# Attention: three lifts on ScalarE scaled to one bit, one mask operation for them, and two lays ahead of the second copy of turned probabilities

## The chip, the cores and the metric

The kernel runs on one core of one Trainium2 chip. The metric is the device time of one execution in microseconds, the median of three runs. The core has TensorE (matmuls, PE in the profile, with its weight loads as PEld), VectorE (DVE), ScalarE (ACT), GpSimd (POOL) and SyncE (SP, which issues DMAs). Each works through its own instructions in order, and they meet at semaphores.

## The reference, cut to what matters

The kernel is a decoder of two layers on an input of 2 x 1024 x 256. The change is in the attention of the second layer, which adds to each score a position term read from a table at a place that the scores themselves decide:

```
def _cope(q, sim, pos_emb):
    G = jax.nn.sigmoid(sim)
    P = jnp.flip(jnp.cumsum(jnp.flip(G, axis=-1), axis=-1), axis=-1)
    P = jnp.minimum(P, T_MAX - 1)
    P_floor = jnp.floor(P)
    P_ceil_i = jnp.ceil(P).astype(jnp.int32)
    P_floor_i = P_floor.astype(jnp.int32)
    E = jnp.einsum('bnc,ct->bnt', q, pos_emb)
    E_ceil = jnp.take_along_axis(E, P_ceil_i, axis=-1)
    E_floor = jnp.take_along_axis(E, P_floor_i, axis=-1)
    w = P - P_floor
    return w * E_ceil + (1.0 - w) * E_floor
...
sim = jnp.einsum('bid,bjd->bij', q, k) * scale
sim = sim + _cope(q, sim, pos_emb)
attn = jax.nn.softmax(sim, axis=-1)
out = jnp.einsum('bij,bjd->bid', attn, v)
```

There are 32 pairs of batch and head, 1024 queries and keys each, and 64 table entries (knots).

## The kernel before, in words

The attention works in **units** of four tiles of 128 queries (`UT = 4`). There are two units to a head, 32 to a pass of 16 heads, and two passes: 64 units. The loop body of unit n does two things at once. It finishes unit n (scores, softmax, product with v), and it *encodes* unit n+1: it finds the position term for its first 256 keys. Where the running sum of gates has not reached the last knot within 256 keys, further blocks of keys are encoded by code that is entered on a flag (`extra_blocks`); few units need it.

**VectorE** is programmed by `encode`. Four scans make the positions, `floors16` holds their whole part (0 to 63) as 16-bit integers. The table lookup is a tree over the six bits of the floor, from level 5 down to level 0. At a level, the lower half of each window is laid into `routed` by ScalarE (`lay`), and VectorE overwrites it with the upper half where a mask is not zero (`copy_predicated`, here called the **pick** of that level). The mask of level L is bit L of the floor at the window's start plus an offset: the **lift** adds the offset (`lifted[:, L-1] = start + h-1-r`, with h = 2 to the L), and `bit` then ANDs with `1 << L`. Level 0 uses `odd` and needs no lift. Lifts of levels 5, 4 and 3 are made by VectorE (L1552); those of levels 2 and 1 by ScalarE (`lift_by_scalar`, L1451), as h activations each, one for every offset r. Pick L needs lay L, and lay L needs pick L+1, since both write into the two halves of `routed` by turns.

Between these steps, at four places (`between(t)`), VectorE makes the logits of tile t of unit n (`logits_of`, L1693), which waits for the scores of that tile; and once the output of unit n-1 (`finish`, L1702). After pick 0 come two products, four more scans and `slants` (L1594), which TensorE needs for the next unit's first tile.

`Chain` (`link`) orders VectorE against itself: `link(x)` issues x and waits until it is complete, `link.tick(x)` only counts it, and `link.sync()` waits for all counted.

**ScalarE** is programmed by a list for unit n: lays (L1462), lifts (L1451), the four exponentials (`exponential`, L1467), four copies of turned probabilities out of PSUM (`turned`, L1474), the next table and the gates.

**TensorE** does for tile t+1 `attend` (five matmuls of 128x512, after the logits of tile t have freed the banks) and `take_slants` (L1326, then one more 128x512 matmul, which completes the scores), then `apply` of tile t-1 (probabilities times v, L1349, which needs `turned_out` of that tile), and `turn` of tile t (L1337, transposes of the exponentials). With the third tile come the table and gate scores of unit n+2. At the end of the body stand `attend(n+1, 0)`, `apply` of tile 2, `turn` of tile 3, then the wait for `slants`, `take_slants(n+1, 0)` and `apply` of tile 3. All orders are written out by hand; nothing is scheduled by a planner.

Of the kernel before, what the change touches and what calls it, by code (L numbers as in the profile page):

```python
# [22 lines left out]
ALU = mybir.AluOpType  # L23
# [24 lines left out]
WB = 256  # L48
# [988 lines left out]
LIFTED_BY_SCALAR = 2  # L1037
# [6 lines left out]
def build_attention(nc, a, keep, scratch):  # L1044
    with ExitStack() as ctx:
# [75 lines left out]
        def flat(ap):  # L1121
            return ap.rearrange("p j t -> p (j t)")
# [126 lines left out]
        def _(pe):  # L1249
# [117 lines left out]
            with pe.Fori(0, passes) as i:  # L1367
                for n in range(count):
# [3 lines left out]
                    for t in range(UT - 1):  # L1372
                        attend(n, t + 1, n * UT + t + 1)
                        take_slants(n, t + 1)
                        if t:
                            apply(n, t - 1)
                        if t == UT - 2:
# [9 lines left out]
                        turn(n, t)  # L1387
# [11 lines left out]
        def _(act):  # L1399
# [45 lines left out]
            def lift_by_scalar(g, level):  # L1445
                if level == LIFTED_BY_SCALAR:
                    act.wait_ge(sig["floors16"], g + 1)
                h = 1 << level
                starts, windows = window_starts(level)
                for r in range(h):  # L1450
                    last = nc.scalar.activation(windows[:, :, r, :], starts[:, :, r, :], ACT.Copy, bias=float(h - 1 - r))  # L1451
# [40 lines left out]
            with act.Fori(0, passes) as i:  # L1492
                for n in range(count):
                    m = n + 1
                    lay(m, n, 5)
                    lift_by_scalar(n, 2)
                    lift_by_scalar(n, 1)
                    exponential(n, 0)
                    lay(m, n, 4)
                    turned(n, 0)  # L1500
                    exponential(n, 1)
                    lay(m, n, 3)
                    lay(m, n, 2)
                    exponential(n, 2)
                    turned(n, 1)
                    lay(m, n, 1)
# [11 lines left out]
        def _(dve):  # L1518
# [3 lines left out]
            def encode(m, g, made, between=lambda t: None, finish_last=lambda: None):  # L1522
# [5 lines left out]
                for t in range(UT):  # L1528
                    scan = nc.vector.tensor_tensor_scan(posn[:, :, t], gates[:, 0, t, :], caps, OFFSET, ALU.add,  # L1529
                                                        ALU.min)  # L1530
                    if t < UT - 1:
# [12 lines left out]
                link.tick(nc.vector.tensor_tensor(steps16[:, 1:WB, :], floors16[:, 1:WB, :], floors16[:, 0:WB - 1, :],  # L1544
                                                  ALU.subtract))

                def lift(level):
                    if level <= LIFTED_BY_SCALAR:
                        dve.wait_ge(sig["lifted"], g * LIFTED_BY_SCALAR + LIFTED_BY_SCALAR + 1 - level)
                        return  # L1550
# [4 lines left out]
                def bit(level):  # L1555
                    link.sync()
                    link(nc.vector.tensor_scalar(lifted[:, level - 1], lifted[:, level - 1], 1 << level, None,  # L1557
                                                 ALU.bitwise_and))

                for level in reversed(range(LEVELS)):  # L1560
                    if level:
                        lift(level)
                    if level == 3:
                        dve.wait_ge(sig["counted"], g + 1)
                        nc.vector.tensor_reduce(flags[:, 1:2], bank[0:1, 7, 0:UT], AX.X, ALU.max).then_inc(
                            sig["flag"], 1)
                        finish_last()
                    elif level == 2:
                        between(2)
                    elif level == 1:  # L1570
                        link.tick(nc.vector.tensor_scalar(
                            flat(frac[:]).bitcast(I32), flat(posn[:]).bitcast(I32), FRACTION_BITS, OFFSET_BITS,
                            ALU.bitwise_and, ALU.bitwise_or))
                        link.tick(nc.vector.tensor_scalar(odd[:], floors16[:], 1, None, ALU.bitwise_and))
                    elif level == 0:
                        between(3)
                        link.sync()
                    if level:
                        bit(level)
                    if level == 4:  # L1580
                        between(1)
                    dve.wait_ge(sig["laid"], g * LEVELS + LEVELS - level)
                    out, _, upper = halves(level, slope_rows)
                    nc.vector.copy_predicated(out, mask_of(level), upper).then_inc(sig["picked"], 1)  # L1584

# [489 lines left out]
```

## Time and profile before

| what | value |
|---|---|
| median of 3 runs | 3651.32 us (3650.96 to 3659.38) |
| profiled execution | 3647.76 us, span 3646.0 us |
| TensorE busy over the span | 2813.8 us (77%) |
| VectorE | 2481.1 us (68%) |
| ScalarE | 1642.6 us (45%) |
| GpSimd | 222.8 us (6%) |
| mean granted TensorE clock | 0.858 |

The shares are means over stages with different limits. The attention with the change lies between about 1101 and 2997 us of the span; what the change does is to be read there. Times in the rows below are microseconds from the start of the span unless marked ns. A granted clock of 1.00 is 2.4 GHz and one of 0.50 is 1.2 GHz.

### The profile page before, as it was taken

To read this page: it belongs to the slowest core of one execution; us is meant where nothing else is said; L and a number is where in the kernel's file an instruction comes from. 1 tells how busy PE (TensorE), PEld (TensorE's weight loads), DVE (VectorE), ACT (ScalarE), POOL (GpSimd) and SP (SyncE) were. 2 spreads that over 40 slices of the span, in tenths; PEclk is the share of its full clock that TensorE was granted. 3 is DMA by queue.
4 is the path that set the end of the run, shared out by engine and by line. 5 is a ranking of instruction groups with operands and counts; after the bars stand their busy time and mean duration, and the time that the engine had idled before them with its cause. 6 is when DMAs were issued, how large, how long until landed. Compare 5 with 4: busy or idle time off the path is not lost. (4 is left out here: it accounts for less than half of the span.)

```text
span 3646.0 us, 46590 instructions
## 1 busy us (share of the span) xinstructions
PE 2813.8 (77%) x17664; PEld 2097.1 (58%) x17664; DVE 2481.1 (68%) x4204; ACT 1642.6 (45%) x2294; POOL 222.8 (6%) x137
## 2 busy tenths in 40 slices
PE   4667667766846978877999799999978576887888
PEld 3456555545634656655666566666646355666666
DVE  3544454445348999999999799999999882323222
ACT  1222212222216757755777577777757461111111
POOL 0000000000010000100010000100101000000000
PEclk8788778878878889978988888888889787998999
DMA  3011101110132212211221212212212123131111
GB/s 109 18 34 52 52 6 46 52 48 7 49 86 39 42 22 42 41 23 22 42 41 24 41 24 42 41 23 42 41 23 41 21 42 88 41 79 45 41 41 44
DMA packets 301621, 151.29 MB, mean 41 GB/s; under 512 B 204643, under 2 KB 293094, under 8 KB 301030
## 3 DMA queue, kind: packets, MB, share of 16 engines
q1 hardware_dynamic: 301286, 147.39, 17.6%
q8 instruction: 140, 2.29, 0.3%
q14 instruction: 195, 1.60, 0.1%
HBM read 101.23 MB, written 46.14 MB: 40 GB/s over the span
## 5 line engine op out<-in xcount | busy, mean ns | idle before, releaser
L1256 PE MATMUL banks_at<-at_k,at_q 128*128 128x512 bf16 (+2 forms) x3126 | 620.0, 335 | 89.7 <-DVE at_minus_top L1693 87.4
L1349 PEld LDWEIGHTS banks_at<-at_v,at_probs_t 128*128 128x128 f32 x4096 | 510.0, 202 | 149.7 <-ACT at_probs_t L1474 95.4
L1349 PE MATMUL banks_at<-at_v,at_probs_t 128*128 128x64 f32 x4096 | 534.2, 287 | 12.1 <-DVE at_out L1702 6.9
L1462 ACT COPY at_routed<-at_routed 128x1024 f32<-128x1024 f32 x325 | 339.6, 1045 | 243.1 <-DVE at_routed L1584 243.1
L1256 PEld LDWEIGHTS banks_at<-at_k,at_q 128*128 128x128 bf16 x3126 | 247.5, 103 | 302.1 <-DVE at_minus_top L1693 117.3
L1584 DVE COPY_PREDICATED at_routed<-at_lifted,at_routed 128x1024 f32<-128x1024 int16 x260 | 342.8, 1318 | 21.5 <-ACT at_routed L1462 14.5
L1326 PE MATMUL banks_at<-at_slants,keep_ident 128*128 128x256 f32 x514 | 280.4, 635 | 91.5 <-DVE at_slants L1594 91.5
L1474 ACT COPY at_probs_t<-banks_at 128x1024 f32<-128x1024 f32 x256 | 257.0, 1004 | 145.9 <-PE banks_at L1337 145.9
L1693 DVE CUSTOM_DVE_ANT_0 at_logits<-banks_at,at_cope 128x1024 f32<-128x1024 f32 x256 | 311.3, 1216 | 2.2
L1467 ACT ACTIVATE at_logits<-at_logits,at_minus_top 128x1024 f32<-128x1024 f32 x256 | 293.6, 1147 | 4.6 <-DVE at_minus_top L1693 0.7
L1337 PE MATMUL banks_at<-keep_ident,at_logits 128*128 128x128 f32 x2048 | 290.8, 289 | 0.0
L1337 PEld LDWEIGHTS banks_at<-keep_ident,at_logits 128*128 128x128 f32 x2048 | 262.6, 156 | 33.9 <-issue 28.7
L1236 POOL MEMSET at_cope<- 128x3072 f32 x65 | 173.2, 2664 | 1699.8 <-DVE at_minus_top L1693 1623.1
L1451 ACT ACTIVATE at_lifted<-at_floors 128x256 int16<-128x256 int16 (+1 forms) x390 | 154.4, 474 | 95.0 <-DVE at_floors L1539 95.0
L1326 PEld LDWEIGHTS banks_at<-at_slants,keep_ident 128*128 128x128 f32 x514 | 110.7, 225 | 148.7 <-DVE at_slants L1594 107.3
L1529 DVE TENSOR_TENSOR_SCAN at_posn<-at_gates,at_cap 128x256 f32<-128x256 f32 x260 | 158.3, 673 | 42.2 <-DVEq L1177 19.1
L1591 DVE TENSOR_TENSOR_SCAN at_cope<-at_one,at_slopes,at_passed 128x256 f32<-128x256 f32 x260 | 174.1, 732 | 2.3
L1557 DVE TENSOR_SCALAR at_lifted<-at_lifted 128x1024 int16<-128x1024 int16 x325 | 138.0, 425 | 6.7
L148 POOL TENSOR_TENSOR l_rstd<-l_veps,keep_minus_half 128x2 f32<-128x2 f32 x50 | 34.6, 691 | 1682.8 <-DVE l_veps L138 1682.8
L1552 DVE TENSOR_TENSOR at_lifted<-at_floors,at_lifts 128x1024 int16<-128x1024 int16 x195 | 132.8, 681 | 0.0
L1462 ACT COPY at_routed<-at_slopes 128x1024 f32<-128x1024 f32 x65 | 67.9, 1045 | 121.9 <-DVEq L1597 98.8
L160 PE MATMUL banks_l<-keep_ident,l_h 128*128 128x128 f32 x168 | 33.0, 329 | 103.0 <-DVE l_h L141 103.0
(286 smaller groups left out, 4300.2 us busy)
## 6 DMA issues: line engine op xcount, KB each, us to landing
at_k<-scratch_k SPq DMA_DIRECT2D x36, 384.0 KB, 5.1
scratch_q<-l_q SPq DMA_DIRECT2D x16, 768.0 KB, 5.8
scratch_k<-l_k SPq DMA_DIRECT2D x16, 768.0 KB, 5.3
l_w<-in_L_ffn_w SPq DMA_DIRECT2D x16, 704.0 KB, 4.9
at_q<-scratch_q SPq DMA_DIRECT2D x72, 128.0 KB, 3.2
at_q<-scratch_q SPq DMA_DIRECT2D x36, 256.0 KB, 4.0
at_k<-scratch_k SPq DMA_DIRECT2D x36, 256.0 KB, 5.8
at_v<-scratch_v SPq DMA_DIRECT2D x36, 256.0 KB, 6.0
```

The lines of the kernel that those rows point to most:

```text
L1236: nc.gpsimd.memset(cope[:, m % 2, :, WB:S], 0.0).then_inc(sig["filled"], 1)
L1256: last = nc.tensor.matmul(out, q[:, slot, tile, query_part, :], keys(key_part), start=(step == 0), stop=(step == len(PRODUCTS) - 1))
L1326: nc.tensor.matmul(bank[:, 2, 0:WB], ident[:], slants[:, m % 2, :, t], start=False, stop=False)
L1337: last = nc.tensor.transpose(bank[:, 4 + m // 4, (m % 4) * P:(m % 4 + 1) * P], logits[:, done % 2, m * P:(m + 1) * P], ident[:])
L1349: last = nc.tensor.matmul(bank[:, 6, t * DH:(t + 1) * DH], probs_t[:, done % 2, m * P:(m + 1) * P], v[:, slot, m, :], start=(m == 0), stop ...
L1462: nc.scalar.copy(out, lower).then_inc(sig["laid"], 1)
L1467: nc.scalar.activation(logits[:, done % 2, :], logits[:, done % 2, :], ACT.Exp, scale=-1.0, bias=minus_top[:, n % 2, t:t + 1], accum_out=t ...
L1474: nc.scalar.copy(probs_t[:, done % 2, :], bank[:, 4:6, :].rearrange("p n c -> p (n c)")).then_inc(sig["turned_out"], 1)
L1529: scan = nc.vector.tensor_tensor_scan(posn[:, :, t], gates[:, 0, t, :], caps, OFFSET, ALU.add, ALU.min)
L1584: nc.vector.copy_predicated(out, mask_of(level), upper).then_inc(sig["picked"], 1)
L1591: link.tick(nc.vector.tensor_tensor_scan(cope[:, m % 2, t, 0:WB], ones, passed[:, :, t], slope_rows[:, KNOTS - 1, t:t + 1], ALU.mult, ALU. ...
L1693: nc.vector.tensor_tensor_reduce(logits[:, done % 2, :], bank[:, 2:4, :].rearrange("p n c -> p (n c)"), cope[:, n % 2, t, :], -1.0, 3.0e38 ...
```

## The change

`LIFTED_BY_SCALAR` goes from 2 to 3: ScalarE also makes the lift of level 3, in eight activations of 128 elements a partition. It scales each lift, level 3 by 1, level 2 by 2 and level 1 by 4, so that the wanted bit is bit 3 in all three. One VectorE AND over 3072 elements a partition then makes the three masks, in place of three over 1024. On VectorE the lift of level 4 moves ahead of the AND and pick of level 5, and `steps16` behind the lift of level 5. On ScalarE the lifts are spread out (level 3 before the first exponential, level 2 after it, level 1 after lay 4), the first copy of turned probabilities moves from behind lay 4 to behind lay 3, the second from ahead of lay 1 to behind it. On TensorE the turn of tile 2 moves ahead of the table and gate scores.

```diff
-LIFTED_BY_SCALAR = 2
+LIFTED_BY_SCALAR = 3
...
                         if t:
                             apply(n, t - 1)
+                        turn(n, t)
                         if t == UT - 2:
...
                             gate_scores(n + 2, n)
-                        turn(n, t)
...
-                h = 1 << level
+                h, scale = 1 << level, float(1 << LIFTED_BY_SCALAR - level)
                 starts, windows = window_starts(level)
                 for r in range(h):
-                    last = nc.scalar.activation(windows[:, :, r, :], starts[:, :, r, :], ACT.Copy, bias=float(h - 1 - r))
+                    last = nc.scalar.activation(windows[:, :, r, :], starts[:, :, r, :], ACT.Copy, scale=scale,
+                                                bias=scale * (h - 1 - r))
...
                     lay(m, n, 5)
+                    lift_by_scalar(n, 3)
+                    exponential(n, 0)
                     lift_by_scalar(n, 2)
+                    lay(m, n, 4)
                     lift_by_scalar(n, 1)
-                    exponential(n, 0)
-                    lay(m, n, 4)
-                    turned(n, 0)
                     exponential(n, 1)
                     lay(m, n, 3)
+                    turned(n, 0)
                     lay(m, n, 2)
                     exponential(n, 2)
+                    lay(m, n, 1)
                     turned(n, 1)
-                    lay(m, n, 1)
                     lay(m, n, 0)
...
+                def bit(levels, value):
+                    link(nc.vector.tensor_scalar(lifted[:, levels], lifted[:, levels], value, None, ALU.bitwise_and))
...
+                lift(5)
+                link.tick(nc.vector.tensor_tensor(steps16[:, 1:WB, :], floors16[:, 1:WB, :], floors16[:, 0:WB - 1, :],
+                                                  ALU.subtract))
+                lift(4)
+                link.sync()
+                bit(slice(4, 5), 1 << 5)
+                pick(5)
+                bit(slice(3, 4), 1 << 4)
+                between(1)
+                pick(4)
+                dve.wait_ge(sig["counted"], g + 1)
+                nc.vector.tensor_reduce(flags[:, 1:2], bank[0:1, 7, 0:UT], AX.X, ALU.max).then_inc(sig["flag"], 1)
+                finish_last()
+                dve.wait_ge(sig["lifted"], (g + 1) * LIFTED_BY_SCALAR)
+                bit(slice(0, LIFTED_BY_SCALAR), 1 << LIFTED_BY_SCALAR)
+                pick(3)
+                between(2)
+                pick(2)
```

The instructions that VectorE has from `steps16` to pick 2, in the first encoding of the program, where no logits stand between, before:

```order
L1544 TENSOR_TENSOR at_steps<-at_floors 128x1020
L1552 TENSOR_TENSOR at_lifted<-at_floors,at_lifts 128x1024
L1557 TENSOR_SCALAR at_lifted<-at_lifted 128x1024
L1584 COPY_PREDICATED at_routed<-at_lifted,at_slopes 128x1024
L1552 TENSOR_TENSOR at_lifted<-at_floors,at_lifts 128x1024
L1557 TENSOR_SCALAR at_lifted<-at_lifted 128x1024
L1584 COPY_PREDICATED at_routed<-at_lifted,at_routed 128x1024
L1552 TENSOR_TENSOR at_lifted<-at_floors,at_lifts 128x1024
L1565 TENSOR_REDUCE at_flags<-banks_at 1x1
L1557 TENSOR_SCALAR at_lifted<-at_lifted 128x1024
L1584 COPY_PREDICATED at_routed<-at_lifted,at_routed 128x1024
L1557 TENSOR_SCALAR at_lifted<-at_lifted 128x1024
```

And VectorE at the same place in the changed kernel:

```order
L1549 TENSOR_TENSOR at_lifted<-at_floors,at_lifts 128x1024
L1561 TENSOR_TENSOR at_steps<-at_floors 128x1020
L1549 TENSOR_TENSOR at_lifted<-at_floors,at_lifts 128x1024
L1553 TENSOR_SCALAR at_lifted<-at_lifted 128x1024
L1558 COPY_PREDICATED at_routed<-at_lifted,at_slopes 128x1024
L1553 TENSOR_SCALAR at_lifted<-at_lifted 128x1024
L1558 COPY_PREDICATED at_routed<-at_lifted,at_routed 128x1024
L1571 TENSOR_REDUCE at_flags<-banks_at 1x1
L1553 TENSOR_SCALAR at_lifted<-at_lifted 128x3072
L1558 COPY_PREDICATED at_routed<-at_lifted,at_routed 128x1024 x2
```

One lift and two ANDs are gone, one AND has three times the elements, and no AND stands between picks 3 and 2 any more.

ScalarE from lay 5 of unit n+1 through the second exponential and what follows, before (the activation into `at_logits` is the exponential, the copy from `banks_at` the turned probabilities):

```order
L1462 COPY at_routed<-at_slopes 128x1024
L1451 ACTIVATE at_lifted<-at_floors 128x64x4 x4
L1451 ACTIVATE at_lifted<-at_floors 128x128x4 x2
L1467 ACTIVATE at_logits,at_total<-at_logits,at_minus_top 128x1024
L1462 COPY at_routed<-at_routed 128x1024
L1474 COPY at_probs_t<-banks_at 128x1024
L1467 ACTIVATE at_logits,at_total<-at_logits,at_minus_top 128x1024
L1462 COPY at_routed<-at_routed 128x1024 x2
```

ScalarE at the same place in the changed kernel:

```order
L1463 COPY at_routed<-at_slopes 128x1024
L1451 ACTIVATE at_lifted<-at_floors 128x32x4 x8
L1468 ACTIVATE at_logits,at_total<-at_logits,at_minus_top 128x1024
L1451 ACTIVATE at_lifted<-at_floors 128x64x4 x4
L1463 COPY at_routed<-at_routed 128x1024
L1451 ACTIVATE at_lifted<-at_floors 128x128x4 x2
L1468 ACTIVATE at_logits,at_total<-at_logits,at_minus_top 128x1024
L1463 COPY at_routed<-at_routed 128x1024
L1475 COPY at_probs_t<-banks_at 128x1024
L1463 COPY at_routed<-at_routed 128x1024
```

Eight small activations are added at the front, and the first copy of turned probabilities, which stood before the second exponential, now stands behind it and behind lay 3.

## Rows read from the trace of the kernel before

**Rows 1.** Busy time by stretch (us, instructions); PEclk is the granted TensorE clock.

```profile
core 0: us, PE busy (x) PEld busy (x) DVE busy (x) ACT busy (x) POOL busy (x), PEclk, DMA share, GB/s
1101.00:2969.00 1868.00, 1557.43 (x10482) 1116.25 (x10482) 1766.72 (x2916) 1261.80 (x1842) 170.52 (x64) 0.87 0.17 33
2233.12:2239.95 6.83, 6.38 (x25) 4.20 (x24) 6.69 (x11) 4.56 (x9) 0.00 (x0) 0.52 0.01 2
1506.00:1553.00 47.00, 40.79 (x306) 29.27 (x305) 45.88 (x71) 34.60 (x49) 5.33 (x2) 1.00 0.21 41
```

**Rows 2.** VectorE's timeline in one unit: start, us, engine, line, operation, [idle before <-releaser].

```profile
2233.12 0.68 DVE L1539 TENSOR_SCALAR at_floors<-at_posn 128x1024 int16<-128x1024 int16 x1
...
2234.86 0.68 DVE L1544 TENSOR_TENSOR at_steps<-at_floors 128x1020 int16<-128x1020 int16 x1
...
2235.47 0.68 DVE L1552 TENSOR_TENSOR at_lifted<-at_floors,at_lifts 128x1024 int16<-128x1024 int16 x1
...
2236.18 0.43 DVE L1557 TENSOR_SCALAR at_lifted<-at_lifted 128x1024 int16<-128x1024 int16 x1
2236.64 1.31 DVE L1584 COPY_PREDICATED at_routed<-at_lifted,at_slopes 128x1024 f32<-128x1024 int16 x1
...
2241.38 0.68 DVE L1552 TENSOR_TENSOR at_lifted<-at_floors,at_lifts 128x1024 int16<-128x1024 int16 x1
...
2241.97 0.14 DVE L1565 TENSOR_REDUCE at_flags<-banks_at 1x1 int32<-1x4 f32 x1
...
2242.57 0.42 DVE L1557 TENSOR_SCALAR at_lifted<-at_lifted 128x1024 int16<-128x1024 int16 x1
...
2243.29 1.31 DVE L1584 COPY_PREDICATED at_routed<-at_lifted,at_routed 128x1024 f32<-128x1024 int16 x1 [0.30 <-ACT at_routed L1462]
...
2248.93 1.32 DVE L1584 COPY_PREDICATED at_routed<-at_lifted,at_routed 128x1024 f32<-128x1024 int16 x1 [0.15 <-ACT at_routed L1462]
...
2260.41 0.69 DVE L1539 TENSOR_SCALAR at_floors<-at_posn 128x1024 int16<-128x1024 int16 x1
```

**Rows 3.** Groups by line and form: count, busy us, mean ns, idle before.

```profile
L1663 DVE TENSOR_SCALAR at_lifted<-at_lifted 128x256 int16<-128x256 int16 x30 | 6.8, 226 | 1.0
L1451 ACT ACTIVATE at_lifted<-at_floors 128x256 int16<-128x256 int16 x260 | 86.8, 404 | 95.0 <-DVE at_floors L1539 95.0
L1451 ACT ACTIVATE at_lifted<-at_floors 128x512 int16<-128x512 int16 x130 | 73.7, 614 | 0.0
```

**Rows 4.** ScalarE's timeline in the same unit.

```profile
2233.84 2.38 ACT L1451 ACTIVATE at_lifted<-at_floors 128x256 int16<-128x256 int16 x6 [1.24 <-DVE at_floors L1539]
...
2241.01 1.15 ACT L1467 ACTIVATE at_logits<-at_logits,at_minus_top 128x1024 f32<-128x1024 f32 x1
...
2242.16 1.03 ACT L1462 COPY at_routed<-at_routed 128x1024 f32<-128x1024 f32 x1
...
2244.63 1.05 ACT L1462 COPY at_routed<-at_routed 128x1024 f32<-128x1024 f32 x1 [1.44 <-DVE at_routed L1584]
```

**Rows 5.** TensorE's timeline in the same unit.

```profile
2235.00 2.31 PE L1256 MATMUL banks_at<-at_k,at_q 128*128 128x512 bf16 x5 [0.45 <-DVE at_minus_top L1693]
...
2238.42 1.65 PE L1337 MATMUL banks_at<-keep_ident,at_logits 128*128 128x128 f32 x8
...
2240.31 1.25 PE L1256 MATMUL banks_at<-at_k,at_q 128*128 128x512 bf16 x5 [0.24 <-DVE at_minus_top L1693]
...
2242.28 0.40 PE L1256 MATMUL banks_at<-at_k,at_q 128*128 128x512 bf16 x1
...
2242.80 1.97 PE L1349 MATMUL banks_at<-at_v,at_probs_t 128*128 128x64 f32 x16
...
2244.61 1.05 PE L1337 MATMUL banks_at<-keep_ident,at_logits 128*128 128x128 f32 x8
...
2257.93 1.15 PE L1326 MATMUL banks_at<-at_slants,keep_ident 128*128 128x256 f32 x2 [1.12 <-DVE at_slants L1594]
...
2259.13 2.58 PE L1349 MATMUL banks_at<-at_v,at_probs_t 128*128 128x64 f32 x16
```

More of the change, by code:

```diff
@@ L1543, in encode @@
                 dve.wait_ge(sig["floors16"], g + 1)
-                link.tick(nc.vector.tensor_tensor(steps16[:, 1:WB, :], floors16[:, 1:WB, :], floors16[:, 0:WB - 1, :],
-                                                  ALU.subtract))
                 def lift(level):
-                    if level <= LIFTED_BY_SCALAR:
-                        dve.wait_ge(sig["lifted"], g * LIFTED_BY_SCALAR + LIFTED_BY_SCALAR + 1 - level)
-                        return
                     starts, windows = window_starts(level)
@@ L1553, in lift, with pick @@
                         windows, starts, lifts[:, level - 1].rearrange("p (i r) t -> p i r t", r=1 << level), ALU.add))
[L1555 to L1581, printed above, removed]
+                def bit(levels, value):
+                    link(nc.vector.tensor_scalar(lifted[:, levels], lifted[:, levels], value, None, ALU.bitwise_and))
+                def pick(level):
                     dve.wait_ge(sig["laid"], g * LEVELS + LEVELS - level)
@@ L1584, in encode @@
                     nc.vector.copy_predicated(out, mask_of(level), upper).then_inc(sig["picked"], 1)
+                lift(5)
[16 more added lines that the diff above has]
+                pick(2)
+                link.tick(nc.vector.tensor_scalar(
+                    flat(frac[:]).bitcast(I32), flat(posn[:]).bitcast(I32), FRACTION_BITS, OFFSET_BITS,
+                    ALU.bitwise_and, ALU.bitwise_or))
+                link.tick(nc.vector.tensor_scalar(odd[:], floors16[:], 1, None, ALU.bitwise_and))
+                pick(1)
+                between(3)
+                link.sync()
+                pick(0)
                 link.tick(nc.vector.tensor_tensor(passed[:, 0, :], floors16[:, 0, :], slope_rows[:, 0, :], ALU.mult))
```

## The prediction, made before the changed kernel ran

> **What bounds the kernel now.** I read the busy times by stretch first. Between 1101 and 2969 us VectorE is busy 1766.7 of 1868 us, TensorE 1557.4, ScalarE 1261.8 [rows 1]. So the attention is VectorE's, with about 5% idle, most of it in the few long units. The stretch holds 65 encodings (two activations of 512 elements each, 130 in all); the AND of a further block has 30 instances, five to a block, so six units are long ones [rows 3]. The others repeat like the one that the timelines show. From floors to floors it takes 2260.41 - 2233.12 = 27.29 us [rows 2]. In it VectorE waits only twice: 0.30 us ahead of pick 3 and 0.15 ahead of pick 1, both times for ScalarE's lay [rows 2].
>
> TensorE has more room, but not in every place. It waits 1.12 us for slants, 0.45 and 0.24 us for logits [rows 5], and a part of its work runs at the lower clock. In the first 6.83 us of the unit the granted clock is 0.52 (1.2 GHz), and the mean over the attention is 0.87 [rows 1]. That is (1 - 0.87) x 2 x 1868 = 486 us at the lower level, or about 6.8 us in nearly every unit once the long units have taken their larger share. The clock falls behind the stretch in which TensorE waited 1.12 us for slants and then had the sparse work of slants and apply. The price stands in two pairs of rows: five matmuls of attend take 2.31 us at the lower level and 1.25 at the higher, the eight transposes of turn 1.65 and 1.05 [rows 5]. Here, at the start of the unit, that costs nothing, since the scores so delayed are not waited for.
>
> **The change on VectorE.** All times below are from the start of floors in the shown unit.
> - The lift of level 3 goes: from its start to that of the next operation 2241.97 - 2241.38 = 0.59 us [rows 2].
> - Three ANDs go. Each holds the engine 0.46 us (2236.18 to 2236.64) [rows 2]: 1.38. One over 3072 elements comes. It isn't in the trace. An AND takes 0.43 us for 1024 elements [rows 2] and 0.226 for 256 [rows 3], so 0.27 us for each further 1024: 0.97, and 1.00 to the next start. Bounds: 0.96 by the means, 1.76 if it ran at the rate of floors (0.69 us for 1024 [rows 2], 0.52 for each 1024 more). I take 1.00, since it is the same operation, in place, on adjacent data. Saved: 0.38.
> - An operation that waits for the one before it starts 0.71 us behind a lift (2235.47 to 2236.18), one that doesn't 0.61 (2234.86 to 2235.47) [rows 2]. The new order has one such wait less: 0.11.
>
> That is 1.08 us. The waits follow from the other engines.
>
> **The change on ScalarE.** Four activations of 256 and two of 512 take 2.38 us in a row, against singles of 0.404 and 0.614 [rows 3, 4]; the overlap is thus about 0.09 each. By 0.21 us for each 256 elements one of 128 takes 0.30 alone and 0.205 in a row; eight take 1.64 (bounds: 8 x 0.10, no fixed cost, to 8 x 0.40, the nearest row). The Trainium skill ("VectorE: DVE Perf Modes", section on the TRN2 errata) has a fixed cost for each ScalarE operation from SBUF and wants operands of 512 elements and more; a 128-element copy would be 350 cycles, which at 1.2 GHz is an estimate of 0.29 us, eight without overlap 2.3. The trace's 0.404 for 256 agrees. By either, this is hidden, as the next lines show.
>
> The list of ScalarE, laid against VectorE's new times (an exponential to the next start 1.15, a lay 1.03 to 1.05 [rows 4], less 0.09 of overlap to the next start, 0.04 to 0.10 to be seen by the other engine):
> - lift 3 from 0.72 (as now [rows 2, 4]), first exponential 2.36, lift 2 3.51, free at 4.75. Pick 5 starts at 4.12 and ends at 5.44, so lay 4 waits until 5.48. The added 1.64 us lie in 0.7 us of slack here and in the exponentials' room; even at 8 x 0.29 lay 4 isn't late. Lift 1 runs 6.43 to 7.47, second exponential to 8.62, lay 3 to 9.67.
> - VectorE: logits 1 at 5.78, pick 4 6.93, flags 8.13, output 8.4, the joint AND 8.73 to 9.73, pick 3 at 9.75 (10.17 now). Its wait is nearly gone.
> - Logits 2 at 10.95. Pick 3 ends 11.07, lay 2 runs 11.11 to 12.16, pick 2 at 12.26. It has lost the AND that filled this time: wait 0.17.
> - Lay 1 stands ahead of the turned copy and starts when pick 2 is done, 13.63 to 14.68; VectorE is ready at 14.52, pick 1 at 14.78: wait 0.26. With the turned copy still ahead of it lay 1 would be 0.9 later.
> - Logits 3 at 15.99, pick 0 about 1.3 us later, as now; from there to the next floors nothing on VectorE changes.
>
> Waits were 0.26 + 0.12 beyond the normal spacing, they are now 0.02 + 0.17 + 0.26: 0.07 more. The sum is -1.08 + 0.07 = **-1.01 us a unit**, 26.28 us. If nothing else answered, 65 encodings would give -66 us.
>
> **What answers: TensorE.** The first turned copy now stands behind lay 3 and ends at 10.56, where it was done by 8.0. The apply of tile 0 needs it. TensorE has completed the scores of tile 2 at about 9.45 (attend 0.12 earlier than the 2240.31 of now [rows 5]) and sits idle to 10.6: a new gap of 1.15 us, behind and ahead of sparse work (slants, apply). At the other end the 1.12 us in front of slants vanish: turn 2 goes ahead of the tables, apply 1 and what follows start later, turn 3 ends at 24.2 when slants are complete at 23.7. So the longest gap between sparse work moves from the end of the unit to its middle.
>
> What stands behind it there is not free. Apply 0 at 10.6 (1.81 to the next start, 2242.80 to 2244.61), turn 1 12.41 to 13.46, then attend, slants and the last matmul, 2.37 us (2240.31 to 2242.28 + 0.40) [rows 5]: the scores of tile 3 are complete at 15.8, and logits 3 wants them at 15.99. The margin is 0.2. If the clock is down there, turn costs 0.60 and attend 1.06 more [rows 5]: VectorE waits 1.66 - 0.2 = **1.45 us** (0 if the fall misses them, 2.1 if apply, too, takes 0.6 more, as 2.58 against 1.97 [rows 5]). A unit with the fall there takes 27.7 us, one without 26.3.
>
> How often it falls there the trace can't say. Of now it shows that a wait of 1.12 us between sparse work is followed by a fall in nearly every unit, but also one stretch of 47 us at 1.00 throughout with the same waits [rows 1]. Ends: never and always. The balance is at 1.01/1.45 = 70% of the units. I take three in four. For the 57 ordinary units that is 57 x (-1.01 + 0.75 x 1.45) = +4 us. The long units and the first encoding keep their gain, 8 x 1.01 = -8 us, as the core's other engines stand still for most of them. Sum -4 on the profiled 3647.8; the median lies 3.5 above the profile, so **3648 us**.
>
> **Rivals.**
> 1. The clock doesn't fall in front of turn 1. For it: the gap of 1.15 us is little longer than the 1.12 that now and then has no fall behind it [rows 1, 5]. Result: -1.01 x 65 = -66 us, 3586; with a few falls 3590 to 3630. The Trainium skill ("TensorE: Matmul & The Clock Gate", Part 1) lets the clock go down after an idle stretch and up after a busy one; by its figure for that stretch no gap of this schedule would bring it down and the time would be this rival's. The measured falls behind 1.12 us speak against it.
> 2. Slower: the clock is down from apply 0 through attend of tile 3 in nearly every unit. Place: the wait of logits 3. Price 2.1 - 1.01 = +1.1 for each, less the long units: up to +55 us, 3700; at the 1.45 in every unit +17, 3668. It decides from the 70% on. For it: every unit but a few has a fall now.
> 3. The joint AND runs at 1.76 us. Then pick 3 is 0.8 late and takes most of the gain; without falls -13 us, with the margin of tile 3's scores grown to 1.0 the falls cost less: 3640. Against it: the same operation over 1024 elements is much faster than that of floors.
>
> **Chances.** A measurement of this kernel tells 0.3% (11 us) from no change. No net change (a fall in most units, rival 3 among it): 0.45. Faster by more: 0.35, about two thirds of it rival 1 in full. Slower by more: 0.20, rival 2. The range that leaves no more than two in ten outside is 3588 to 3674; that of the likeliest case alone is 3638 to 3660.
>
> **What the changed profile would show.** The AND over 3072 at 0.96 to 0.97 us; lift activations of 128 at 0.30; 0.02, 0.17 and 0.26 us of wait ahead of picks 3, 2 and 1; no wait of TensorE for slants, but 1.1 to 1.2 us ahead of apply 0. The deciding row is the idle time ahead of logits 3 by TensorE: about 1.4 us in units of 27.7 us with a granted clock of 0.5 at turn 1, none in units of 26.3 us. I am wrong if the clock stays up there, or if logits 3 waits for another reason than turn and attend at the lower level.

## The result: slower by 0.8%, outside the range

The changed kernel takes 3683.74 us (median of 6 runs, 3673.4 to 3690.31), the kernel before 3653.44 (6 runs, 3650.96 to 3659.38). The ratio is 1.0077 with a 95% interval of [1.0059, 1.0095]. The forecast was 3648 us with a range up to 3674, so the time lies where rival 2 had put it (3668 to 3700). The profiled execution takes 3682.27 us.

The page of the changed kernel, by part and group (busy us, mean ns, idle before and what ended it):

```profile
PE 2813.7 (76%) x17664; PEld 2123.0 (58%) x17664; DVE 2422.8 (66%) x4009; ACT 1753.8 (48%) x2814; POOL 222.7 (6%) x137
...
L1349 PE MATMUL banks_at<-at_v,at_probs_t 128*128 128x64 f32 x4096 | 539.7, 289 | 60.7 <-ACT at_probs_t L1475 60.7
...
L1694 DVE CUSTOM_DVE_ANT_0 at_logits<-banks_at,at_cope 128x1024 f32<-128x1024 f32 x256 | 311.7, 1217 | 96.8 <-PE banks_at L1256 94.6
...
L1326 PE MATMUL banks_at<-at_slants,keep_ident 128*128 128x256 f32 x514 | 274.8, 624 | 20.3 <-DVE at_slants L1595 20.3
```

VectorE has lost 58 us of work (2481.1 to 2422.8) and the kernel is 34.5 us longer in these two executions. In place of that work stand 94.6 us of waits for scores ahead of logits, where the kernel before had next to none. TensorE hardly waits for slants any more (20.3 us, one long wait at an edge), but 60.7 us for turned copies ahead of apply.

The two operations that the trace of before didn't show, grouped by form, came out as priced:

```profile
L1451 ACT ACTIVATE at_lifted<-at_floors 128x128 int16<-128x128 int16 x520 | 110.9, 296 | 59.3 <-DVE at_floors L1541 59.3
...
L1553 DVE TENSOR_SCALAR at_lifted<-at_lifted 128x3072 int16<-128x3072 int16 x65 | 61.7, 949 | 0.0
```

**Three kinds of units.** Measured from floors to floors, the 57 ordinary units of the changed kernel fall into groups: 21 of 26.18 us on average, 17 of 27.62, 18 of 29.45, and one of 27.0. "Long" is said below of the 18; the units with further blocks of keys, over 32 us each, are not among the 57. "Sparse" is said, as in the prediction, of apply and slants: fp32 matmuls of 64 or 256 columns, with weight loads between them. The mean is 27.66, where the kernel before has 27.23. One of each kind, as neighbours, and the whole attention, as busy times by stretch (the eighth figure is the granted TensorE clock):

```profile
core 0: us, PE busy (x) PEld busy (x) DVE busy (x) ACT busy (x) POOL busy (x), PEclk, DMA share, GB/s
2252.90:2279.02 26.12, 23.18 (x169) 16.95 (x167) 25.57 (x40) 21.54 (x38) 2.66 (x1) 0.93 0.35 67
2279.02:2306.56 27.54, 25.05 (x168) 18.11 (x168) 25.52 (x40) 21.55 (x38) 2.66 (x1) 0.88 0.03 7
2306.56:2336.02 29.46, 26.02 (x168) 19.47 (x168) 25.55 (x40) 21.61 (x38) 2.66 (x1) 0.83 0.31 60
1108.00:2972.00 1864.00, 1522.89 (x10302) 1116.66 (x10303) 1683.14 (x2683) 1349.14 (x2316) 167.77 (x63) 0.87 0.17 33
```

VectorE has the same 25.5 us of work in all three; what differs is the clock of TensorE and how long VectorE waits for its scores. The mean clock over the attention is 0.87, as in [rows 1]: the lower level is not more frequent than before, it stands elsewhere.

The timeline of the first of them (start, us, engine, line, operation), VectorE:

```profile
2252.90 0.69 DVE L1541 TENSOR_SCALAR at_floors<-at_posn 128x1024 int16<-128x1024 int16 x1
...
2261.63 0.95 DVE L1553 TENSOR_SCALAR at_lifted<-at_lifted 128x3072 int16<-128x3072 int16 x1
...
2262.65 1.30 DVE L1558 COPY_PREDICATED at_routed<-at_lifted,at_routed 128x1024 f32<-128x1024 int16 x1
...
2265.06 1.35 DVE L1558 COPY_PREDICATED at_routed<-at_lifted,at_routed 128x1024 f32<-128x1024 int16 x1
...
2267.52 1.32 DVE L1558 COPY_PREDICATED at_routed<-at_lifted,at_routed 128x1024 f32<-128x1024 int16 x1 [0.20 <-ACT at_routed L1463]
...
2268.80 1.22 DVE L1694 CUSTOM_DVE_ANT_0 at_logits<-banks_at,at_cope 128x1024 f32<-128x1024 f32 x1
```

From floors, picks 3, 2 and 1 and logits 3 start at 9.75, 12.16, 14.62 and 15.90; forecast were 9.75, 12.26, 14.78 and 15.99. They answer to the picks of [rows 2]. The clock goes down in this unit, too, but at a place where it costs nothing, in the attend of tile 2, which takes 1.85 us in place of 1.25:

```profile
2259.98 1.85 PE L1256 MATMUL banks_at<-at_k,at_q 128*128 128x512 bf16 x5 [1.95 <-DVE at_minus_top L1694]
```

It is back up before turn 1 begins. Of the 21 units of this kind, six are like this one; in the other 15 it doesn't fall between there and logits 3. So they are units without a *costly* fall, and not without any.

The second unit, TensorE and what waits for it (apply 0, turn 1, attend of tile 3; then logits 3):

```profile
2289.63 2.26 PE L1349 MATMUL banks_at<-at_v,at_probs_t 128*128 128x64 f32 x16 [1.16 <-ACT at_probs_t L1475]
...
2291.68 1.91 PE L1337 MATMUL banks_at<-keep_ident,at_logits 128*128 128x128 f32 x8
...
2293.39 1.86 PE L1256 MATMUL banks_at<-at_k,at_q 128*128 128x512 bf16 x5
...
2296.40 1.23 DVE L1694 CUSTOM_DVE_ANT_0 at_logits<-banks_at,at_cope 128x1024 f32<-128x1024 f32 x1 [1.40 <-PE banks_at L1256]
```

The gap of 1.16 us ahead of apply 0 is there, turn 1 takes 1.91 us in place of the 1.05 of [rows 5], and logits 3 waits 1.40. In all 17 units of this kind the clock falls behind that gap, 11.6 to 12.8 us after floors. The third unit, from attend of tile 2 on:

```profile
2313.64 1.25 PE L1256 MATMUL banks_at<-at_k,at_q 128*128 128x512 bf16 x5 [1.95 <-DVE at_minus_top L1694]
...
2317.16 3.67 PE L1349 MATMUL banks_at<-at_v,at_probs_t 128*128 128x64 f32 x16 [0.94 <-ACT at_probs_t L1475]
...
2320.63 1.92 PE L1337 MATMUL banks_at<-keep_ident,at_logits 128*128 128x128 f32 x8
...
2322.34 2.34 PE L1256 MATMUL banks_at<-at_k,at_q 128*128 128x512 bf16 x5
...
2325.81 1.23 DVE L1694 CUSTOM_DVE_ANT_0 at_logits<-banks_at,at_cope 128x1024 f32<-128x1024 f32 x1 [3.35 <-PE banks_at L1256]
```

And its stretches by busy time; the last line is of the first unit:

```profile
2306.56:2314.90 8.34, 5.85 (x35) 3.79 (x35) 8.23 (x15) 7.04 (x19) 0.00 (x0) 1.00 0.01 2
2315.20:2325.20 10.00, 9.05 (x34) 6.61 (x33) 6.99 (x9) 7.20 (x9) 0.00 (x0) 0.50 0.87 168
2316.00:2325.00 9.00, 8.05 (x32) 6.46 (x32) 6.19 (x8) 6.40 (x8) 0.00 (x0) 0.50 0.94 183
2263.00:2268.00 5.00, 4.63 (x32) 3.75 (x32) 4.80 (x7) 4.30 (x6) 0.00 (x0) 0.91 0.84 196
```

Here the clock falls at about 2315.0, behind the wait of 1.95 us for logits 1 and *ahead* of the gap in front of apply 0, and it stays at 1.2 GHz until attend of tile 3 is done. Apply takes 3.67 us where [rows 5] has 1.97, and turn 1 and attend run at the lower level too. Logits 3 waits 3.35 us. All 18 long units are like this one: the clock is down from 7.6 to 8.7 us after floors until about 18.5. The DMA engines are busy in this stretch, but they are as busy in the first unit (0.84 from 2263 to 2268), whose turn 1 and attend of tile 3 aren't slow for it.

The wait for logits 1 is long only in the changed kernel. In the unit of [rows 5] it is 0.24 us, since attend and turn 0 ahead of it run at the lower clock. In the changed kernel the fall at the end of the unit is gone, the unit mostly begins at full clock, and TensorE is done early. It waits 1.94 to 1.96 us in 41 ordinary units, and behind this the clock falls in 24 of them (the 18 long ones and six of the first kind); where the wait is shorter, it falls there in none. No run changed this wait alone, so that it is the cause of the early fall is not shown. Why one unit has that fall and another, with the same wait, has not, stays open too.

### The profile page after: what moved, and what is told of

The parts are those of the page before. It is cut to its first block and busy times, and to the rows that moved or that the text cites. A ratio compares the mean times of both kernels' runs of the same rounds, so it can differ in the third digit from the quotient of the medians.

```text
span 3680.5 us, 46784 instructions
## 1 busy us (share of the span) xinstructions
PE 2813.7 (76%) x17664; PEld 2123.0 (58%) x17664; DVE 2422.8 (66%) x4009; ACT 1753.8 (48%) x2814; POOL 222.7 (6%) x137
## 5 line engine op out<-in xcount | busy, mean ns | idle before, releaser
L1256 PE MATMUL banks_at<-at_k,at_q 128*128 128x512 bf16 (+2 forms) x3126 | 604.2, 333 | 148.2 <-DVE at_minus_top L1694 146.6
L1349 PEld LDWEIGHTS banks_at<-at_v,at_probs_t 128*128 128x128 f32 x4096 | 523.2, 204 | 196.9 <-ACT at_probs_t L1475 173.6
L1349 PE MATMUL banks_at<-at_v,at_probs_t 128*128 128x64 f32 x4096 | 539.7, 289 | 60.7 <-ACT at_probs_t L1475 60.7
L1256 PEld LDWEIGHTS banks_at<-at_k,at_q 128*128 128x128 bf16 x3126 | 256.0, 104 | 356.7 <-DVE at_minus_top L1694 168.6
L1694 DVE CUSTOM_DVE_ANT_0 at_logits<-banks_at,at_cope 128x1024 f32<-128x1024 f32 x256 | 311.7, 1217 | 96.8 <-PE banks_at L1256 94.6
L1337 PE MATMUL banks_at<-keep_ident,at_logits 128*128 128x128 f32 x2048 | 305.2, 299 | 0.0
L1451 ACT ACTIVATE at_lifted<-at_floors 128x128 int16<-128x128 int16 (+2 forms) x910 | 271.1, 372 | 59.3 <-DVE at_floors L1541 59.3
L1326 PE MATMUL banks_at<-at_slants,keep_ident 128*128 128x256 f32 x514 | 274.8, 624 | 20.3 <-DVE at_slants L1595 20.3
L1337 PEld LDWEIGHTS banks_at<-keep_ident,at_logits 128*128 128x128 f32 x2048 | 272.2, 163 | 28.0 <-ACT at_logits L1468 15.8
L1553 DVE TENSOR_SCALAR at_lifted<-at_lifted 128x1024 int16<-128x1024 int16 (+1 forms) x195 | 116.2, 596 | 2.3
L1941 ACT COPY l_o_t<-banks_l 128x1024 f32<-128x1024 f32 x34 | 32.9, 1015 | 160.4 <-PE banks_l L1845 160.4
```

Of the source, the lines that this page charges most:

```text
L1256: last = nc.tensor.matmul(out, q[:, slot, tile, query_part, :], keys(key_part), start=(step == 0), stop=(step == len(PRODUCTS) - 1))
L1326: nc.tensor.matmul(bank[:, 2, 0:WB], ident[:], slants[:, m % 2, :, t], start=False, stop=False)
L1337: last = nc.tensor.transpose(bank[:, 4 + m // 4, (m % 4) * P:(m % 4 + 1) * P], logits[:, done % 2, m * P:(m + 1) * P], ident[:])
L1349: last = nc.tensor.matmul(bank[:, 6, t * DH:(t + 1) * DH], probs_t[:, done % 2, m * P:(m + 1) * P], v[:, slot, m, :], start=(m == 0), stop ...
L1694: nc.vector.tensor_tensor_reduce(logits[:, done % 2, :], bank[:, 2:4, :].rearrange("p n c -> p (n c)"), cope[:, n % 2, t, :], -1.0, 3.0e38 ...
```

## The experiments

Theory A: the idle gap ahead of apply 0 brings TensorE's clock down, and the scores of tile 3 are then late. (For the long units the timeline above allows only a weaker form: the clock is down already, and the gap keeps it from coming back.) Against it stood B, that ScalarE with eight more activations makes its lays and copies late, C, that the turn of tile 2 ahead of the table costs, and D, that the place of the table matters by itself. Ordinary units of every kernel, from floors to floors in its profiled execution. Each ratio is against executions of the kernel before in the same round, whose medians went from 3653.4 to 3656.3 us:

| kernel | median us | ratio to before, 95% | mean unit | units under 26.8 / 26.8 to 27.4 / to 28.5 / over |
|---|---|---|---|---|
| before | 3653.44 | 1 | 27.23 | 1 / 46 / 10 / 0 |
| changed | 3683.74 | 1.0077 [1.0059, 1.0095] | 27.66 | 21 / 1 / 17 / 18 |
| table in the gap | 3589.59 | 0.9815 [0.9799, 0.9831] | 26.31 | 56 / 1 / 0 / 0 |
| turned copy back | 3658.94 | 1.0002 [0.9992, 1.0011] | 27.30 | 0 / 45 / 12 / 0 |
| before, copy late only | 3704.6 | 1.0135 [1.0118, 1.0152] | 28.12 | 1 / 0 / 43 / 13 |
| copy before exponential 1 | 3637.44 | 0.9939 [0.9919, 0.996] | 27.05 | 16 / 36 / 5 / 0 |
| turn 2 back | 3732.05 | 1.0204 [1.0188, 1.022] | 28.63 | 0 / 1 / 34 / 22 |
| table repeated in the gap | 3599.08 | 0.9834 [0.9819, 0.9849] | 26.36 | 56 / 1 / 0 / 0 |
| table in the gap, waits filled | 3571.06 | 0.9761 [0.9748, 0.9774] | 25.99 | 56 / 1 / 0 / 0 |
| table in the gap, lay 1 back | 3659.13 | 1.0002 [0.9993, 1.0012] | 27.27 | 0 / 34 / 23 / 0 |
| sparse work in the gap | 3642.2 | 0.9969 [0.9955, 0.9983] | 26.92 | 47 / 1 / 0 / 9 |
| before, table early | 3658.22 | 1.0007 [0.9997, 1.0017] | 27.26 | 1 / 49 / 7 / 0 |

**Table in the gap.** From the changed kernel, on TensorE:

```diff
                         take_slants(n, t + 1)
+                        if t == 1:
+                            ...
+                            pe.wait_ge(sig["flag"], n + 1)
+                            make_table(n + 2, n)
                         if t:
                             apply(n, t - 1)
                         turn(n, t)
                         if t == UT - 2:
-                            ...
-                            pe.wait_ge(sig["flag"], n + 1)
-                            make_table(n + 2, n)
```

> The changed kernel, with one move on TensorE: the table and first-block scores of unit n+2 (24 small bf16 matmuls for the table and 64 keys, about 0.75 us) are issued behind the scores of tile 2, ahead of apply of tile 0, where TensorE waits 1.15 us for the first turned copy. Nothing else differs. Theory A (the idle gap ahead of apply 0 brings the clock down, and turn 1 and attend of tile 3, or apply 0 too, then run at 1.2 GHz and make logits 3 late): the gap shrinks to about 0.4 us with dense work in it, falls there become rare, units of 27.6 and 29.5 us turn into units of about 26.2. 57 ordinary units times (27.66 - 26.2) = -83 us against the changed kernel: about 3600 us, faster than the kernel before by 1.4%. Theory B (ScalarE's eight added activations make its lays and copies late) and theory C (the turn of tile 2 ahead of the table is what costs): no change, 3684 us, since ScalarE's list and the place of turn 2 stay.

Measured: 3589.59 us. All units but one are about 26.3. TensorE's timeline in one of them shows the two small groups in the gap and the 0.45 us that remain of it; turn 1 takes 1.04:

```profile
2106.23 0.40 PE L1256 MATMUL banks_at<-at_k,at_q 128*128 128x512 bf16 x1
2106.47 0.51 PE L1256 MATMUL banks_at<-at_pos,at_q 128*128 128x64 bf16 x12
2106.81 0.51 PE L1256 MATMUL banks_at<-at_k,at_q 128*128 128x64 bf16 x12
2107.78 2.00 PE L1349 MATMUL banks_at<-at_v,at_probs_t 128*128 128x64 f32 x16 [0.45 <-ACT at_probs_t L1476]
2109.61 1.04 PE L1337 MATMUL banks_at<-keep_ident,at_logits 128*128 128x128 f32 x8
```

The waits of logits for scores in the attention, from the list of waits (us in total, times, longest), fell from 91.3 us to 6.0:

```profile
DVE at_logits L1695 <- PE banks_at L1256: 6.0, 21, 0.4
```

A is borne out, B and C are not: ScalarE's list and the place of turn 2 are those of the changed kernel. D was open until the next run.

**Table repeated in the gap.** The same edit, but the old place keeps its table too, and the added one signals nothing: `make_table(n + 2, n, False)`.

> The changed kernel, with the 24 small matmuls of the table issued twice: once more in the gap ahead of apply 0, as filling only, and again at their old place, from where their results are taken. No other order changes. Theory A: the filling alone keeps the clock up, units of 29.5 us go, about 26.3 us a unit: 3590 to 3610 us. Rival D (moving the table away from the end of the unit was what helped in the run with the table in the gap, since TensorE's later work came earlier): no gain here, 3684 us or 0.7 us a unit more.

Measured: 3599.08 us. More work on TensorE, nothing moved, and 85 us fewer than the changed kernel. So it is the filling of the gap, not the early table, that helps. That settles A against D. What the filling does is seen in units where the clock falls early. One of 26.41 us, which begins at 1741.12:

```profile
1741.20:1749.20 8.00, 5.52 (x34) 3.48 (x34) 7.89 (x13) 6.71 (x19) 0.00 (x0) 1.00 0.01 2
1749.40:1752.70 3.30, 3.30 (x32) 2.55 (x31) 3.14 (x5) 2.69 (x5) 0.00 (x0) 0.50 0.16 40
1752.80:1767.50 14.70, 14.70 (x128) 11.99 (x127) 14.12 (x21) 11.76 (x16) 2.66 (x1) 1.00 0.01 3
```

The clock falls at the same place as in the long unit above, but it is back before turn 1. 24 ordinary units of this run are so (18 with the table in the gap), and they cost about 0.3 us each. The falls behind the gap are gone altogether. So the filling takes away the short falls and ends the early ones; it doesn't prevent these.

**Before, table early.** The move of the first experiment on the kernel before.

> The kernel before with nothing but the table moved ahead of apply 0. Theory A: there TensorE waits for nothing ahead of apply 0 that costs, and VectorE's own sum of 27.0 to 27.2 us sets the unit; the move makes apply 0, turn 1 and the scores of tile 3 about 0.6 us later, against a margin of about 1.2: no change, 3650 to 3660 us. If the early table is a gain by itself (rival D), 3600 us.

Measured: 3658.22 us, no change. Here logits hardly wait for scores, with the table early or not, and VectorE's own 27.2 us set the unit.

**Sparse work in the gap.** From the changed kernel:

```diff
                         take_slants(n, t + 1)
+                        if t == 1:
+                            pe.wait_ge(sig["flag"], n + 1)
+                            for m in range(TILES // 2):
+                                nc.tensor.matmul(bank[:, 7, 0:DH], ident[:], v[:, units[n][0], m, :], start=True, stop=True)
                         if t:
```

> The changed kernel with four added fp32 matmuls (identity times v, 64 columns, into a part of a bank that the table overwrites later) in the gap ahead of apply 0: the same kind of sparse work as apply itself, about 0.9 us long, where the repeated table had 0.75 us of bf16 work. Their result isn't used. Theory A1 (it is TensorE's idle time in the middle of the unit that brings the clock down): the gap is filled, about 3600 us, as with the repeated table. Theory A2 (sparse work counts for little, so the stretch from the scores of tile 2 to turn 1 stays too thin): units of 27.6 and 29.5 us remain, 3660 to 3685 us.

Measured: 3642.2 us, between the two: 47 units of 26.36 us and 9 of 29.83. The four matmuls in one unit, and the line of this run's list of waits:

```profile
2005.66 1.00 PE L1378 MATMUL banks_at<-at_v,keep_ident 128*128 128x64 f32 x8
...
DVE at_logits L1698 <- PE banks_at L1256: 50.4, 34, 3.8
```

Neither pure form holds. 28 ordinary units have an early fall; in 19 the clock is back before turn 1, in nine it stays down to about 18.6 us after floors. Filling with fp32 matmuls of 64 columns helps, but half of what the bf16 filling saves is lost to these nine. What TensorE does there counts, not only that it isn't idle.

**Turned copy back.** From the changed kernel, on ScalarE:

```diff
 lay(m, n, 4)
+turned(n, 0)
 lift_by_scalar(n, 1)
 exponential(n, 1)
 lay(m, n, 3)
-turned(n, 0)
```

> The changed kernel, with the first copy of turned probabilities back behind lay 4, ahead of lift 1 and the second exponential. Theory A: apply 0 no longer waits, the falls ahead of turn 1 go, units of 29.5 us are gone. But lay 3 is about 0.9 us later (ScalarE has the copy ahead of it), so pick 3 starts at about 10.7 instead of 9.75 after floors and the units are 27.1 to 27.2 us: 57 x (27.66 - 27.15) = -29 us, about 3655 us. Theory B (load of ScalarE): the same load, no change, 3684 us or more, as lay 3 is later.

Measured: 3658.94 us; 45 units of 27.07 us, as worked out, and 12 of 28.17. The gap ahead of apply 0 and the units of 29.4 us are gone, the gain is too. A later lay 3 costs VectorE 0.9 us a unit, so the gap was the price of the early lay. In ten of the 12 longer units the clock falls at another place, 14 to 18 us after floors.

**Copy before the second exponential.** Lifts 3, exponential 0, lifts 2 and 1, lay 4, `turned(n, 0)`, exponential 1, lay 3.

> The changed kernel with another list on ScalarE: lift 1 moves up behind lift 2 into the time before pick 5 is done (lay 4 then starts about 0.3 us later), and the first turned copy stands behind lay 4, ahead of the second exponential. Theory A: lay 3 is about 0.4 us later than in the changed kernel (pick 3 at 10.1), but apply 0 isn't kept waiting and there is no gap in the middle of the unit: 26.5 to 26.7 us a unit without 29 us units, 57 x (27.66 - 26.6) = -60 us, about 3624 us. Theory B: 3684 us, ScalarE has the same work. If the gap at the end of the unit (the wait for slants) comes back and brings the clock down there, as in the kernel before, it costs little.

Measured: 3637.44 us, 13 more than expected. 16 units take 26.3 us, but 36 take 27.3: logits still waited 46.5 us for scores.

```profile
DVE at_logits L1694 <- PE banks_at L1256: 46.5, 41, 1.3
```

The claim that falls in the middle would be gone without this gap was too strong. TensorE waits 1.95 us for logits 1 ahead of attend of tile 2 here too, and in 36 units the clock went down behind that wait and stayed down to about 15 us after floors, with no gap ahead of apply 0 at all.

**Before, with the late copy only.** `turned(n, 0)` behind `lay(m, n, 3)` in the kernel before.

> The kernel before, with the first copy of turned probabilities moved behind lay 3 and nothing else: two lifts on ScalarE, three masks, turn 2 behind the tables. Theory A: a gap of about 0.85 us opens ahead of apply 0 and the clock falls there in some units. Logits 3 comes 0.8 us later in this kernel than in the changed one, so the margin of the scores of tile 3 is about 1.3 us; a short fall costs 0.4, a long one (apply 0 slow too) about 2.2. Lay 3 comes earlier, which takes 0.25 us of wait off. Sum between -0.2 and +1.2 us a unit: 3640 to 3720 us, slower if anything, with units of 29 us among the rest. Theories B and C: only the gain of 0.25 us a unit, 3639 us, and no long units.

Measured: 3704.6 us, 1.35% slower than before by this move alone. 13 units are of 29.43 us, and in these the clock falls behind the gap of 0.86 us, 12.1 to 12.7 us after floors. The other 43 are of 27.75, though, without such a fall. In both kinds logits 3 doesn't wait; the scans wait for gates, which no theory had named.

```profile
DVE at_posn L1529 <- ACT at_gates L1424: 48.4, 55, 6.2
```

With turn 2 behind the tables, a later apply 0 makes turn 2, the fourth exponential and the gates late. So this run supports A by its 13 units with a fall only, and there the delay arrives by way of the gates.

**Turn 2 back.** In the changed kernel `turn(n, t)` stands again behind `gate_scores(n + 2, n)`.

> The changed kernel with the turn of tile 2 back behind the table and gate scores. Theory A (clock falls behind the gap ahead of apply 0): this edit doesn't touch the gap; it makes turn 2 about 2.0 us later, and with it the third turned copy, the fourth exponential and the gates, which then end at about 25.4 us after floors, where VectorE wants them for the scans at 23.7. So 1.3 to 1.8 us more a unit: 3755 to 3790 us. Theory C (turn 2 ahead of the tables is what made the changed kernel slow): faster than 3684 us, down to 3590.

Measured: 3732.05 us. C is refuted: moving turn 2 was worth 48 us. The waits say where, 1.8 us a unit:

```profile
DVE at_posn L1531 <- ACT at_gates L1424: 101.9, 54, 2.0
...
DVE at_logits L1694 <- PE banks_at L1256: 36.9, 25, 2.7
```

The time is 23 us under the expected span: with the gates late, fewer waits for scores are left (36.9 us against 91.3).

**Table in the gap, lay 1 back.** `turned(n, 1)` ahead of `lay(m, n, 1)` again.

> The kernel with the table in the gap, with lay 1 back behind the second turned copy, as before the change. The copy then runs 13.5 to 14.5 us after floors and lay 1 14.4 to 15.5, so that pick 1 starts at 15.6 instead of 14.8: 0.8 us a unit more, 65 times: +50 us, about 3640 us. If lay 1 ahead of the copy was worth nothing (pick 1 waiting for another thing), no change: 3590 us.

Measured: 3659.13 us, 70 more than with lay 1 first. 34 units are of 27.07 us, the 0.8 us of the working. The other 23 are of 27.58, which is 12 of the 19 us by which the time is above the expected 3640. In them the clock falls early, apply 0 and turn 1 end later, and pick 1 waits 1.6 us for its lay in place of 1.0: lay 1 now stands behind the copy that needs turn 1.

**Table in the gap, waits filled.** On VectorE, `odd` and `steps16` exchange their places and the small product moves ahead of logits 3:

```diff
 lift(5)
-link.tick(... steps16 ...)
+link.tick(... odd ...)
 lift(4)
...
 link.tick(... frac ...)
-link.tick(... odd ...)
+link.tick(... steps16 ...)
 pick(1)
+link.tick(... passed[:, 0, :] ...)
 between(3)
...
-link.tick(... passed[:, 0, :] ...)
```

> The kernel with the table in the gap, with three small VectorE operations moved into the waits that are left: steps (0.60 us to the next start) goes from the early part into the wait ahead of pick 1, odd (0.45) takes its place there, and the first of the products (0.15) goes ahead of logits 3, where pick 0 waits 0.15 for its lay. Between picks 3 and 0 the chain pick, lay, pick holds 2.51 us a level whatever stands between, and 0.26 us of wait ahead of pick 1 takes up the 0.15 that steps is longer than odd. Gain 0.15 + 0.15 = 0.30 us a unit, 65 times: -19 us, about 3571 us. If VectorE's waits aren't what they seem (each wait ended by something else), no change: 3590 us.

Measured: 3571.06 us, and the fastest kernel of the study: 2.4% under the kernel before, 3.1% under the changed one (3571.06 / 3683.74). Its waits for lays and scores:

```profile
DVE at_routed L1559 <- ACT at_routed L1464: 4.8, 6, 1.3
...
DVE at_logits L1695 <- PE banks_at L1256: 0.2, 1, 0.2
```

## Why the prediction was wrong, point by point

- **VectorE's own sum held.** -1.01 us a unit, to 26.28, was forecast; units without a costly fall take 26.18. The joint AND took 0.949 us (0.97 forecast), the small activations 0.296 (0.30), the turned copy of tile 0 ended at 10.55 after floors (10.56), the gap was 1.16 where the clock was up (1.15). Pick 3 no longer waits; the waits ahead of picks 2 and 1 are 0.08 and 0.20, forecast were 0.17 and 0.26.
- **The wait for slants went**, as worked out, and the place where the clock falls moved to the middle of the unit. Repeating the table in the gap, which changes nothing else, shows that the gap ahead of apply 0 brings the short falls and prolongs the long ones.
- **The short fall held as a sum**: 1.40 us of wait ahead of logits 3, 1.45 forecast. Its parts didn't, and that they make up for each other is luck. Turn 1 cost 0.86 more (0.60 forecast), attend 0.61 (1.06), and the end of apply 0.29 (nothing).
- **The step that failed** is the price of a fall that takes apply 0 with it: "2.1 if apply, too, takes 0.6 more, as 2.58 against 1.97". Those 2.58 us were of an apply of which only the last 1.6 us ran at 1.2 GHz: it starts at 2259.13, and the clock is down from 2260.1. One wholly at the lower level takes 3.67, 1.7 more, and the wait is 3.35 us. Such a fall was also given no weight in the sum, which took 1.45 for every fall; 18 of 57 units have it.
- **What that is in numbers.** The sum had 0.75 x 57 = 43 falls of 1.45 us. There were 35, which takes 8 x 1.45 = 11 us off. But the 18 long units are 29.45 - 27.62 = 1.83 us longer than those with a short fall, which adds 33. From the means of the units, the 57 cost 57 x (27.66 - 27.23) = +25 us where +4 was forecast: about 20 of the 36 us that the forecast is short.
- **The wait that was left out.** The long falls begin at a place that the prediction doesn't have: behind the 1.95 us for logits 1. It could be seen in the trace of before. The stretch of 47 us at full clock is said to have "the same waits", but only that for slants is the same. The two for logits are 1.15 and 1.83 us there, where [rows 5] has 0.45 and 0.24:

```profile
1528.98 1.25 PE L1256 MATMUL banks_at<-at_k,at_q 128*128 128x512 bf16 x5 [1.15 <-DVE at_minus_top L1693]
...
1534.30 1.25 PE L1256 MATMUL banks_at<-at_k,at_q 128*128 128x512 bf16 x5 [1.83 <-DVE at_minus_top L1693]
```

- **The units with further blocks** did not keep their gain. I gave them and the first encoding -8 us by the argument that the other engines stand still there. The seven intervals over 32 us add up to 316.9 us, before they were 314.7. With the table in the gap they are 306.7, the 8 us less of the forecast: four of them have a costly fall in the middle stretch, too (logits 3 waits 1.5 to 3.3 us). That is another 10 us.
- What is left is about 6 us. Two of them are that six executions of the kernel before have a median 2 us above the three that the forecast started from; the rest is inside the spread of the runs. In the two profiled executions the attention begins 7 us later in the changed kernel (1108 against 1101). It begins at 1104 to 1110 in all experiments, those made from the kernel before among them, so this seems a difference of executions and not of the change.
- **The share of falls** (three in four) was too high, 35 of 57, and the kernel is slower all the same. At the measured price, 83 us in 35 falls or 2.4 us each, the balance is at 1.01/2.4 = 42% of the units and not at 70%.
- **Rivals.** Rival 2 named the place and the time, but not by what happened: it wants the clock down from apply 0 on in nearly every unit at 2.1 us, and it was so in 18 of 57 at 3.35 us. That the time lies in its region is in part luck. The time of rival 1 (no fall) is what the table in the gap makes, 3590 us against 3586 worked out, with falls left that cost next to nothing. Rival 3 (a slow AND) is out by 0.949 us. The Trainium skill ("TensorE: Matmul & The Clock Gate", Part 1) has a figure for idleness by which the clock would have stayed up in this schedule. The measurements differ from it and decide: in nearly all ordinary units of both kernels no idle time of TensorE was over 2 us, and the clock fell in most of them.

## What to carry to other kernels

Where TensorE has slack on average, look at what it does in each stretch. Here a wait that was taken away at one place came back at two others, since at full clock TensorE is done sooner and waits longer for the next logits. The price of a fall is set by what stands behind its place. Price it with every kind of matmul that may run in it, each from a row that lies wholly at 1.2 GHz. And look at where the clock falls in the units themselves before you name the gap that brings it down. If TensorE must wait ahead of sparse work, some bf16 work that is due anyway belongs there; here 24 small matmuls turned a loss of 0.8% into a gain of 1.9%.

## What the runs showed of the hardware

- An apply (eight fp32 matmuls of 64 columns with their 128x128 weight loads) took 1.97 to 2.00 us at 2.4 GHz and 3.67 at 1.2 GHz, which is 1.9 times as long; the fp32 matmuls of slants took 1.06 and 1.09, nearly the same at both levels.
- Filling the same gap with about 0.85 us of bf16 work (2106.47 to 2107.32 in the timeline above) removed the long units altogether (3599 us), with 1.00 us of fp32 work of 64 columns only in part (3642 us, 9 long units).
- Behind a wait of 1.94 to 1.96 us ahead of attend of tile 2 the clock fell in 24 of 41 ordinary units of the changed kernel, behind a shorter one there in none of 15.
- On ScalarE eight activations of 128 elements ran in 1.70 us together at 0.296 us each, so that even these small ones overlapped by 0.1 us.
